# Cross-attention and eight routed experts on one core: expert 0's first inputs from a product with a slot indicator, an early gather, and key stacking on two queues

## The diff under test

For expert 0 the slots filled by the first 15 batches are loaded and gathered early (`load_tokens(0, early=True)`, `gather_slots(0)` with a bound of `T - L`); TensorE transposes them into PSUM and adds to the same PSUM, for the last batch's 224 rows, the product of `xn2` with `slot_of`, which VectorE fills: in the column of a row's slot stands its gate, elsewhere zero. `slot_of` and the list of slot numbers `slots` lie in memory that was a gap. The last batch's last key group is stacked by two queues (heads 0 and 1 by SyncE's, 2 and 3 by GpSimd's). On VectorE the gate's arithmetic is parted from the scaling, and `finish` comes after the split of the inputs. TensorE's `last_routes` moves into the second pass of the `stage` loop, `steps_one` becomes a loop of two halves, the first outputs of `steps` are written once with a small branch (`outputs_from`), and three-tile experts use the four-tile `turn_outputs`.

```diff
-            def load_tokens(e):
-                after(sp, tok_kept, e)
+            def load_tokens(e, early=False):
+                if not early:
+                    after(sp, tok_kept, e)
...
             load_bias(0)
+            sp.dma_start(slots[:], consts[0:TP, C_SLOT:C_SLOT + CAP]).then_inc(slots_in, 16)
+            hold(sp, numbered, 16 + 16 * NT * (B - 1))
+            load_tokens(0, early=True)
             hold(sp, numbered, 16 + 16 * NT * B)
+            hold(sp, xs_in_s, 16 * NST)
             load_tokens(0)
             load_chunk(0, 4)
...
+            def stack_last_keys(b, g):
+
+                hold(pool, k_hi, 8 * b + 2 * g + 2)
+                after(pool, scores_out, NI * b + NS * (g - 1))
+                for s, part in enumerate((0, 0, 1)):
+                    if part == 1:
+                        hold(pool, k_lo, 8 * b + 2 * g + 2)
+                    for j in (2, 3):
+                        pool.dma_start(k_st[32 * s:32 * s + 32, g % 2, j, :].bitcast(F32),
+                                       kq_hl[32 * j:32 * j + 32, K_BUF[g], part, 0:S].bitcast(F32)).then_inc(kst_last, 16)
...
-            send_numbers(B - 1)
-            send_scaled(B - 1)
-            hold(pool, scores_out, NI * B)
-            nc.gpsimd.memset(res[:], 0.0).then_inc(blanked, 1)
-
-            def gather(e, dst, src, index, done):
+
+            def gather(dst, src, index, done, known=T):
 
                 for i in range(NST):
                     pool.indirect_dma_start(
                         out=dst[:, i, :], out_offset=None, in_=src,
                         in_offset=bass.IndirectOffsetOnAxis(ap=index[:, i:i + 1].bitcast(U32), axis=0),
-                        bounds_check=T - 1, oob_is_err=False).then_inc(done, 16)
+                        bounds_check=known - 1, oob_is_err=False).then_inc(done, 16)
 
             def gather_slots(e):
-                hold(pool, tok_in, 16 * (e + 1))
+                hold(pool, tok_in, 16 * (e + 1) if isinstance(e, int) and e == 0 else 16 * (e + 2))
                 after(pool, xs_turned, KC * e)
-                gather(e, xs_in, xrows, tok_next, xs_in_s)
+                known = T - L if isinstance(e, int) and e == 0 else T
...
+            hold(pool, blanked, 1)
+            hold(pool, xrows_kept, 16 * (B - 1))
+            gather_slots(0)
+            send_numbers(B - 1)
+            hold(pool, scores_out, NI * B)
+            nc.gpsimd.memset(res[:], 0.0).then_inc(blanked, 1)
+            hold(pool, xs_in_s, 16 * NST)
+            send_scaled(B - 1)
+            send_rows(B - 1)
             hold(pool, blanked, 2)
             hold(pool, xrows_kept, 16 * B)
-            gather_slots(0)
-            send_rows(B - 1)
             hold(pool, out_kept, 16 * B)
...
+            def spread_tokens():
+
+                dve.wait_ge(slots_in, 16)
+                for i in range(NT):
+                    v.tensor_scalar(slot_of[:, i, :], slots[:], position[:, i:i + 1], factor[:, i:i + 1],
+                                    ALU.is_equal, ALU.mult).then_inc(spread, 1)
...
-            scale_tokens(B - 1)
+            gates(B - 1)
+            spread_tokens()
+            scale_rows(B - 1)
             link.done()
+            split_slots(0)
+            dve.wait_ge(xs_turned, KC)
             finish(B - 1)
 
             dve.wait_ge(probs_ready, NI * B)
             for i in range(NST):
                 v.memset(ps_y[:, i, :], 0.0).then_inc(y_ready, 1)
-            split_slots(0)
             expert(0, first=True)
...
-                if t == 0:
+                if t == 0 and g == 3 and isinstance(b, int) and b == B - 1:
+                    pe.wait_ge(kst_in[1], KQ * (2 * b + 1) + KQ // 2)
+                    pe.wait_ge(kst_last, KQ // 2)
+                elif t == 0:
                     pe.wait_ge(kst_in[g % 2], KQ * (2 * b + g // 2 + 1))
...
             def first_inputs():
-                pe.wait_ge(tok_in, 16)
+                pe.wait_ge(xs_in_s, 16 * NST)
+                pe.wait_ge(counts_read, B + 1)
+                for k in range(KC):
+                    for i in range(NST):
+                        mm(ps_h[:, k, i * TP:(i + 1) * TP], xs_in[:, i, k * P:(k + 1) * P], ident, start=(i == 0), stop=False,
+                           is_transpose=True, skip_group_check=True)
                 with pe.Fori(0, 3):
-                    keep_warm(6)
-                turn_slots(0)
+                    keep_warm(2, ps_y[:, 3, :])
+                pe.wait_ge(spread, NT)
+                for k in range(KC):
+                    for i in range(NT):
+                        last = mm(ps_h[:, k, 0:CAP], xn2[:, i, k * P:(k + 1) * P], slot_of[:, i, :], start=False,
+                                  stop=(i == NT - 1), skip_group_check=True)
+                    last.then_inc(xs_turned, 1)
                 hidden(0, 0)
...
+            def outputs_from(e, tiles, p):
+
+
+                def one(m, i, n, start):
+                    a, d = three[n]
+                    return mm(ps_y[:, i, 0:tiles * TP], w2_hl[:, 0, d, m, i * P:(i + 1) * P],
+                              hid_hl[:, m, a, 0:tiles * TP], start=start, stop=(m == NF - 1 and n == 2),
+                              skip_group_check=True)
+
+                pe.wait_ge(w2_lo, CH * e + 1 + 2 * p)
+                pe.wait_ge(h_lo, FT * e + 1 + 2 * NF * p)
+                with pe.If(p < 1):
+                    for i in range(KC):
+                        pe.wait_ge(y_ready, NST * e + i + 1)
+                        one(0, i, 0, True)
+                with pe.Else():
+                    for i in range(KC):
+                        one(0, i, 0, False)
+                for i in range(KC):
+                    for n in (1, 2):
+                        one(0, i, n, False)
+                for m in range(1, NF):
+                    pe.wait_ge(h_lo, FT * e + m + 1 + 2 * NF * p)
+                    for i in range(KC):
+                        for n in range(3):
+                            last = one(m, i, n, False)
+                last.then_inc(y_chunk, 1)
...
                 with pe.Fori(0, CH // 2) as p:
                     hidden(e, 1, tiles, 2 * p)
-                    with pe.If(p < 1):
-                        outputs(e, 0, tiles)
-                    with pe.Else():
-                        outputs(e, 0, tiles, 2 * p)
-                        with pe.If(p > CH // 2 - 2):
-                            with pe.If(e < E - 1):
-                                turn_slots(e + 1)
+                    outputs_from(e, tiles, p)
+                    with pe.If(p > CH // 2 - 2):
+                        with pe.If(e < E - 1):
+                            turn_slots(e + 1)
                     with pe.If(p < CH // 2 - 1):
                         hidden(e, 2, tiles, 2 * p)
                     outputs(e, 1, tiles, 2 * p)
 
             def steps_one(e):
 
-                hidden_whole(e, 1)
-                outputs_whole(e, 0)
-                for c in range(1, CH - 1):
-                    hidden_whole(e, c + 1)
-                    outputs_whole(e, c)
-                with pe.If(e < E - 1):
-                    turn_slots(e + 1)
-                outputs_whole(e, CH - 1)
+                with pe.Fori(0, 2) as half:
+                    hidden_whole(e, 1, half)
+                    with pe.If(half < 1):
+                        outputs_whole(e, 0, 0, first=True)
+                    with pe.Else():
+                        outputs_whole(e, 0, half)
+                    hidden_whole(e, 2, half)
+                    outputs_whole(e, 1, half)
+                    hidden_whole(e, 3, half)
+                    outputs_whole(e, 2, half)
+                    with pe.If(half < 1):
+                        hidden_whole(e, 4, 0)
+                    with pe.Else():
+                        with pe.If(e < E - 1):
+                            turn_slots(e + 1)
+                    outputs_whole(e, 3, half)
 
...
-                    with pe.If(load > 3 * TP):
+                    with pe.If(load > TP):
                         turn_outputs(e, NST)
                     with pe.Else():
-                        with pe.If(load > TP):
-                            turn_outputs(e, 3)
-                        with pe.Else():
-                            turn_outputs(e, 1)
-
-            last_routes()
+                        turn_outputs(e, 1)
+
             pe.wait_ge(loads_ready, 3)
             with pe.Fori(0, 2) as stage:
                 with pe.If(stage > 0):
+                    last_routes()
                     pe.wait_ge(loads_ready, 4)
                     first_inputs()
```

More of the change, by code:

```diff
@@ L36 @@
 C_ID, C_LOW, C_ONE, C_BASE, C_RANK, C_TOK, C_END = 0, 128, 240, 352, 368, 384, 386
+C_SLOT = C_END
 def wait_alone(eng, sem, count, settled):
@@ L194, in whole @@
         xs_in = over(ctx, "xs_in", [TP, NST, D])
-        gap(ctx, "gap_v", NS * D - NST * D)
+        slot_of = over(ctx, "slot_of", [TP, NT, CAP])
+        gap(ctx, "gap_v", NS * D - NST * D - NT * CAP)
```

(70 more changed lines are left out.)

## The program it belongs to

```python
def attn(x, ctx):                       # x (16, 224, 512), ctx (16, 750, 512), per head 32 columns
    q, k, v = layernorm(x) @ Wq.T * 32 ** -0.5, ctx @ Wk.T, ctx @ Wv.T
    return (sigmoid(q @ k.T) @ v) @ Wo.T
x2 = x + attn(x, ctx)
xf = layernorm(x2).reshape(3584, 512)
probs = softmax(xf @ W_sw + b_sw)       # 8 experts
pmax, routes = max(probs), argmax(probs)
xs = xf * (pmax / pmax)[:, None]        # the gate
pos = running count of earlier rows with the same route
buf[routes, pos] = xs   where pos < 448
y = gelu(buf @ W1 + b1) @ W2 + b2       # W1 (8, 512, 2048), W2 (8, 2048, 512), erf gelu
out = x2 + where(pos < 448, y[routes, pos], xs)
```

## Where the time went without the edit

| what | value |
|---|---|
| time, median of 3 runs (range) | 1710.62 us (1709.42 to 1713.16) |
| the profiled execution's own time | 1709.21 us |
| its span in the profile | 1707.5 us |
| TensorE matmul busy | 1629.8 us, 95% |
| TensorE weight load busy | 1396.7 us, 82% |
| VectorE busy | 768.8 us, 45% |
| ScalarE busy | 772.2 us, 45% |
| GpSimd busy | 306.6 us, 18% |
| chain that ended last: TensorE, VectorE, DMA, issue | 90%, 3%, 2%, 2% |
| mean granted TensorE clock | 0.981 of full speed |

### Profiler output for the unedited kernel

How to read it: one execution, slowest core, us unless ns; L and a number is a source line. 1 busy time by engine, 2 the same in 40 slices (tenths; PEclk the granted TensorE clock), 3 DMA queues, 4 the chain that set the end, 5 groups by cost and what they waited for, 6 DMA issues and landing times.

```text
span 1707.5 us, 33325 instructions
## 1 busy us (share of the span) xinstructions
PE 1629.8 (95%) x11699; PEld 1396.7 (82%) x11700; DVE 768.8 (45%) x1579; ACT 772.2 (45%) x1167; POOL 306.6 (18%) x310
## 2 busy tenths in 40 slices
PE   7999999999999999999999999966799999999975
PEld 6888888888888888888888888845699999999853
DVE  5224334243342442423424334244855556646597
ACT  3634535346354363453634535343534344343464
POOL 0001011011110111101101011012432222404144
PEclk9999999999999999999999999997899999999988
DMA  8546575564755745647456455453553345434353
GB/s 237 129 124 135 134 158 115 131 135 121 156 119 131 152 119 138 139 123 163 111 136 137 127 157 113 98 165 89 173 161 127 125 146 179 140 122 142 127 206 107
DMA packets 102271, 236.81 MB, mean 139 GB/s; under 512 B 28923, under 2 KB 31243, under 8 KB 102112
## 3 DMA queue, kind: packets, MB, share of 16 engines
q1 hardware_dynamic: 89408, 208.52, 45.9%
q0 software_dynamic: 12832, 27.88, 7.0%
HBM read 127.38 MB, written 22.05 MB: 88 GB/s over the span
## 4 chain that ended last, share of the span: by engine, by line
PE 90%; DVE 3%; DMA 2%; issue 2%; POOL 1%; SPq 1%; ACT 0%; DVEq 0%; POOLq 0%; ACTq 0%
PE ps_four L1129 16%; PE ps_four L1104 15%; PE ps_four L1402 12%; PE ps_scores L1164 11%; PE ps_scores L1425 11%; PE ps_four L1182 9%; PE ps_four L1147 5%; PE ps_four L1139 5%; PE ps_four L1193 1%; PE ps_four L1153 1%; DVE w_hl L754 1%; DVE hid_hl L1025 1%; PE ps_scores L1384 1%; PE ps_four L1352 1%; DMA xs_in<-xrows,tok_next 0%
## 5 line engine op out<-in xcount | busy, mean ns | idle before, releaser
L613 ACT ACTIVATE probs<-ps_scores 125x896 f32<-125x896 f32 x384 | 347.3, 919 | 144.7 <-PE ps_scores L1164 143.9
L1104 PE MATMUL ps_four<-ctx_hl,wk_hl 128*128 128x376 f32 x1488 | 300.2, 338 | 0.0
L1129 PE MATMUL ps_four<-wv_hl,ctx_hl 128*125 128x512 f32 x1152 | 272.5, 394 | 0.0
L1129 PEld LDWEIGHTS ps_four<-wv_hl,ctx_hl 128*125 128x125 f32 x1152 | 213.4, 185 | 52.5
L1104 PEld LDWEIGHTS ps_four<-ctx_hl,wk_hl 128*128 128x128 f32 x1488 | 247.0, 189 | 6.8 <-issue 5.4
L1164 PEld LDWEIGHTS ps_scores<-q_st,k_st 96*125 96x125 f32 x1536 | 204.0, 189 | 47.9 <-issue 34.0
L1164 PE MATMUL ps_scores<-q_st,k_st 96*125 96x224 f32 x1536 | 235.0, 281 | 5.9 <-DMA k_st<-kq_hl 4.8
L1402 PE MATMUL ps_four<-xs_hl,w_hl 128*128 128x448 f32 (+1 forms) x1032 | 212.7, 362 | 9.6 <-DVE xs_hl L754 9.6
L754 DVE TENSOR_TENSOR kq_hl<-ps_four,kq_hl 128x375 fp32r<-128x375 f32 x128 | 69.6, 548 | 336.2 <-ACT kq_hl L591 336.2
L754 DVE TENSOR_TENSOR w_hl<-w_raw,w_hl 128x1024 fp32r<-128x1024 f32 x128 | 171.1, 1378 | 100.1 <-ACT w_hl L685 99.5
L1402 PEld LDWEIGHTS ps_four<-xs_hl,w_hl 128*128 128x128 f32 x1032 | 191.3, 191 | 24.6 <-DVE xs_hl L754 8.9
(11 more groups left out here) (144 smaller groups left out, 1553.2 us busy)
## 6 DMA issues: line engine op xcount, KB each, us to landing
k_st<-kq_hl SPq DMA_DIRECT2D x768, 93.8 KB, 2.1
w_raw<-w SPq DMA_DIRECT2D x128, 512.0 KB, 4.4
q_st<-kq_hl SPq DMA_DIRECT2D x192, 112.0 KB
ctx_raw<-ctx_t SPq DMA_DIRECT2D x32, 375.0 KB, 4.6
x_in<-x SPq DMA_DIRECT2D x16, 448.0 KB, 3.9
x_res<-x SPq DMA_DIRECT2D x16, 448.0 KB, 4.3
xrows<-rows POOLq DMA_DIRECT2D x16, 448.0 KB, 3.6
out<-xn POOLq DMA_DIRECT2D x16, 448.0 KB, 9.3
```

The lines of the kernel that those rows point to most:

```text
L613: nc.scalar.activation(probs[0:SP, i % PB].rearrange("p (a h) l -> p a (h l)", a=2), ps_s[0:SP, i % 2, :, 0:2 * L], ACT.Sigmoid).then_inc( ...
L1104: last = mm(bank[:, 0:HALF + 1], w_hl["k"][:, a, k, g * P:(g + 1) * P], ctx_hl[:, c, k, h * (HALF - 1):h * (HALF - 1) + HALF + 1], start=( ...
L1129: last = mm(v_bank(b, t)[0:SP, :], ctx_hl[:, a, k, t * SP:(t + 1) * SP], w_hl["v"][:, c, k, :], start=(k == 0 and n == 0), stop=(k == KC - ...
```

## Forecast, written ahead of the run

TensorE, busy for 95% of the span, was taken to stand behind a chain of transfers before expert 0. The terms 16 + 2.5 - 1 = 17.5 us gave 1693 us; predicted 1693.5 us, range 1688 to 1701 us.

## Timing with the edit

The edit saved 0.8% of the run time.

| | before | changed |
|---|---|---|
| median, 6 runs each (range) | 1711.18 us (1709.42 to 1713.16) | 1697.02 us (1694.98 to 1704.18) |
| the profiled execution's own time | 1709.21 us | 1704.18 us |
| its span | 1707.5 us | 1702.5 us |

The ratio is 0.992, with a 95% interval of 0.9903 to 0.9937: 14 us faster, by 0.8%. The profiled execution of the changed kernel was the slowest of the six, and the one of the kernel before was 2.0 us quicker than its median, so the spans show only 5.0 us of that gain. So the changed kernel was profiled once more (the first experiment), and what the two traces share is what can be relied on.

The account below looks back on a forecast made before the run.

Parts of the forecast that it names:

- a round trip off TensorE's path: Last batch's routing to expert 0: slot numbers to the table (8.06 us) and back (3.94 us) leave the path; 16 us gained.
- the key stacking: Last batch's last key group: GpSimd's six transfers out in 4.5 us instead of 7.6; 2.5 us of a 4.8 us wait back.
- first hidden product: Expert 0 on TensorE: starts near 1160 us instead of 1175.88 us, needing only the gates, ready at 1152.4 us.
- the product: Indicator product ahead of expert 0: eight float32 products of 448 columns, 3.3 us, or 4.5 us at a low clock.
- the skipped pass: Stage loop's first pass, now ahead of the routing: with a three-tile expert's extra transposes it may cost 1 us.
- the way to a slower kernel: Branches and loops in every expert and the skipped pass stall TensorE's instructions, over 2 us per expert, near 1714 us; slower 0.04.
- Expert 0 moved with its start: Expert 0, at VectorE's pace, and the gather for expert 1 should move with the first hidden product, 16 us earlier.

Follow-up runs that it names:

- the first experiment: The changed kernel profiled once more with no edit: 1699.32 us (4 runs) against 1711.23 us before (13 runs), ratio 0.9919 (0.9897 to 0.9941).

## Review

### Why the prediction was right, and which terms were not

The forecast was 1693.5 us (1688 to 1701) by three terms: 16 us from a round trip off TensorE's path, 2.5 us from the key stacking, 1 us lost to the pass over the experts' code. The time was 1697.02 us, so the direction and the main mechanism held, with 14.2 us where 17.1 us were forecast. The terms inside the sum came out less well than the sum.

**The main cause is the round trip.** Before, TensorE could take expert 0's rows only when the last batch's slot numbers had gone to the table (8.06 us) and come back (3.94 us) and the gather had followed. After, it needs only the gates and the slots, which are on the chip, and the rows of the first 15 batches are gathered before the last batch is routed (GpSimd issues them from 1138.4 to 1143.7 us). From the first transpose of the last batch's normed rows to expert 0's first hidden product it took 33.7 us before and 22.7 and 19.6 us in two traces after. When the changed kernel was made to wait for the reloaded numbers again, with all else kept, it took 1711.16 us against 1711.23 us before, ratio 1.000 (0.9989 to 1.0011). All of the net gain hangs on this one wait; what the other parts save is spent by the product and by the pass. What the new order of work on VectorE gives was not measured by itself.

**The first hidden product came later than forecast.** It was put near 1160 us, 16 us earlier than before. It came at 1167.90 and 1164.42 us in the two traces, 8.0 and 11.5 us earlier. The forecast took the gates as ready at 1152.4 us, as in the kernel before; they were ready at 1157.3 and 1155.4 us, since the routing now stands behind the skipped pass. The rest of the shortfall is mostly the product itself. That the time still fell in the range is in part luck: the way through expert 0, from its first hidden product to expert 1's, shrank by 1.4 and 2.1 us, which was not in the sum (1.6 us of it is the first hidden product, 5.1 us at the full clock instead of 6.67 us at a granted clock of 0.76). The two traces also show only 5.0 and 9.8 us of gain in span where the medians show 14.2 and 11.9 us; 2.0 us of that gap is a quick execution in the trace before, and in the first trace the slow one after.

**The product was sized wrong.** The forecast took a group "x4" of the one-tile outputs, 1.88 us, as four plain float32 products, and so came to 3.3 us for eight, 4.5 us at a low clock. The code has two products there. The trace writes two records for one float32 product: eight make x16 in the timeline. Measured were 6.03 us at the full clock, 0.75 us for each, and 6.57 us when the clock was low ahead of it. So this term was short by 2 to 3 us. The Trainium skill ("FP8 and Floating Point Precision", section "TensorE Precision Notes") says that true FP32 takes four passes through the array; the trace agrees, since 448 columns four times at 2.4 GHz are 0.747 us.

**The skipped pass was sized wrong, and it was named.** It was entered with the transposes of a three-tile expert at 1 us together, and named as part of the way to a slower kernel. It held the last batch's transposes for 5.9 us in one trace and 3.2 us in the other, with three transfers of instructions from 1138 to 1146 us. Before, the pass came behind the routing and ended under the wait for the table, where it cost nothing. To leave it out does not win that back: without the pass the transposes started on time, but expert 0 stood for 1.84 us while two transfers of instructions came, and ran its next products slowly, 46.4 us instead of 41.8 us, and the time was 1696.4 us against 1699.32 us for the changed kernel on the same chip, with overlapping intervals.

**The stacking was right, and worth a little more.** The last key group's transfers were split over two queues. The forecast of 2.5 us came from 0.74 us per transfer on GpSimd; its six took 3.06 us, and the wait fell from 4.8 to 1.7 us. With all twelve put back on one queue the kernel took 1702.05 us against 1699.32 us, though the intervals touch. Where the wait is long, the half clock behind it can cost as much again: 2.40 us instead of 1.27 us for 24 products with the values.

**Expert 0 moved with its start**, as forecast: expert 1's first hidden product came 9.4 us earlier where expert 0's came 8.0 us earlier.

**The way to a slower kernel did not come.** Stalls by the new branches in each expert, at over 2 us an expert, would have ended near 1714 us. With the old, longer code put back the ratio was 0.9934 (0.9921 to 0.9946) against 0.992, and from expert 1 to the first chunk of expert 6 it took 394.2 us, between the 394.1 and 394.4 us of the short code. The skipped pass, the other half of that way, did cost its 3 to 6 us, but once and not in every expert.

**One loss was not forecast and is explained only in part.** From the last activation of the first chunk of expert 6, a one-tile expert, to expert 7's it took 46.4 us before, and 47.3 to 50.2 us in all six traces that carry the change in part or whole. The waits of TensorE for a weight chunk (`w_raw`) read (us in total, times, longest): before

```profile
PE ps_four L1371 <- DMA w_raw<-w: 1.8, 1, 1.8
```

and after

```profile
PE ps_four L1421 <- DMA w_raw<-w: 4.2, 1, 4.2
```

The load that TensorE waits for stands on SyncE's queue behind the load of expert 7's slot numbers, and that one waits until expert 5's outputs are stored and GpSimd has copied expert 6's. Before, the store landed in 6.14 us:

```profile
1623.09 6.14 DMA out<-y_sb,tok
```

and in the first trace after

```profile
1614.18 7.11 DMA out<-y_sb,tok
...
1621.70 0.94 POOL tok L564
...
1622.89 0.33 SPq L412
...
1623.77 4.23 DMA w_raw<-w
```

The slot numbers' load started 16.5 us after the start of this stretch before, 18.2 us in all five traces with the short branches, and 17.1 us with the long ones put back, with waits for the weight chunk of 1.8 us, 3.4 to 4.2 us and 2.6 us. So the branches may have a part of about 1 us in it, by the one trace with the long ones. Up to 2.4 us more are the clock of expert 7's first hidden product (7.28 us after, 4.86 us before). A kernel with the start of expert 0 as late as before had the loss too (47.5 us), so the early start is not its cause. There is one trace of the kernel before to compare with; why the store lands later stays open.

### What to carry to other kernels

When data makes a round trip through DRAM only to be reordered, a small product with an indicator matrix built on the chip can take it off the path of the last, exposed piece, and the pieces that are ready can be gathered early. Before a product is costed from a trace row, its count is to be compared with the code, since a record need not be a whole product (here two made one). And work that was free under a wait (here the loading of code) has to be looked for again when the wait goes: it will stand somewhere else.

### What the runs showed of the hardware

- Jumping over code was not free for TensorE: with a pass in which all of the experts' code is skipped, four or five transfers of 16 KB of instructions came between 1130 and 1150 us (a single one without the pass, up to 1157 us), and the engine was held for 2.8 to 6.0 us of exposed time in five traces ("issue" in the chain, with no instruction busy).
- A wait of TensorE of some 5 us (4.8 and 5.2 us) was followed by half-clock stretches, down to 0.52 granted over 12 us in which it was busy for 11.7 us; with longest waits of 1.2 to 1.9 us some executions kept 1.00 and some fell as well (0.66 from 1124 to 1131 us in the second trace of the changed kernel).
- While GpSimd adds two float32 tiles of 112x2048 (4.53 us), a conversion on VectorE that else takes 0.39 us takes 5.09 us; a stall of this kind is seen in the one-tile experts before (4.69 us at 1683 us, and 6.65 us instead of 2.35 us for two splits of weights at 1643 us) and after:

```profile
1635.48 5.09 DVE hid_hl L1063
```
